# Bias and weight of a category in one row: one transfer and one ring in a gathered adaLN product

### What is the reference?

```python
h = einsum('bsd,bdh->bsh', x, W[cat]) + b[cat][:, None, :]
a_scale = max(abs(h), axis=-1) + 1e-8
a_quant = round(clip(h / a_scale * 127, -128, 127))
w_scale = mean(abs(weight)) + 1e-8
w_quant = clip(round(weight / w_scale), -1, 1)
out = x + einsum('bsi,oi->bso', a_quant, w_quant) * (w_scale * a_scale / 127)
```

### What was edited?

The host lays the bias, repeated for 128 partitions, behind each weight row, so that a row has 10 KB in place of 8 KB. One transfer brings both into one ring of 4 slots, and ScalarE seeds from the last 512 columns of a slot. The bias transfers and the bias ring go. The load into a slot now also waits for the seed of the last step that used the slot. The table's column for the bias offset holds the offset in the wider ring; ScalarE and VectorE read it for their splits too. The first category still comes in five transfers.

```diff
-    W_RING, BIAS_RING, XT_RING, Q_RING, STAT_RING = 4, 8, 4, 4, 4
+    W_RING, XT_RING, Q_RING, STAT_RING = 4, 4, 4, 4
...
-        w_raw = sb("w_raw", [P, W_RING * W_FREE])
+        w_raw = sb("w_raw", [P, W_RING * W_ROW])
-        bias = sb("bias", [P, BIAS_RING * H])
...
-                        sp.wait_ge(w_lo_done, freed)
-                    sp.dma_start(w_raw[:, bass.ds(w_offset, W_FREE)],
-                                 cond_w[bass.ds(category, 1), :, :].rearrange("c p f -> (c p) f"),
+                        sp.wait_ge(w_lo_done, freed * PIECES)
+                        sp.sem_inc(raw_freed, 1)
+                        sp.wait_ge(bias_seeded, freed + 1)
+                    sp.dma_start(w_raw[:, bass.ds(raw, W_ROW)],
+                                 cond_wb[bass.ds(category, 1), :, :].rearrange("c p f -> (c p) f"),
                                  ).then_inc(w_loaded[n], 16)
-                    sp.dma_start(bias[:, bass.ds(bias_offset, H)],
-                                 cond_b[bass.ds(category, 1), :].to_broadcast([P, H])).then_inc(w_loaded[n], 16)
                 with sp.Else():
-                    sp.sem_inc(w_loaded[n], 32)
+                    sp.sem_inc(w_loaded[n], 16)
...
-            def seed(bias_offset, n):
-                act.activation(cond_ps[n % COND_BANKS][:, :], bias[:, bass.ds(bias_offset, H)],
+            def seed(raw, n):
+                act.activation(cond_ps[n % COND_BANKS][:, :], w_raw[:, bass.ds(raw + W_FREE, H)],
                                ACT.Copy).then_inc(bias_seeded, 1)
...
-                        act.activation(w_hi[:, bass.ds(at, PIECE)], w_raw[:, bass.ds(at, PIECE)],
+                        act.activation(w_hi[:, bass.ds(at, PIECE)], w_raw[:, bass.ds(raw + piece * PIECE, PIECE)],
...
-                        dve.tensor_tensor(w_lo[:, bass.ds(at, PIECE)], w_raw[:, bass.ds(at, PIECE)],
+                        dve.tensor_tensor(w_lo[:, bass.ds(at, PIECE)], w_raw[:, bass.ds(raw + piece * PIECE, PIECE)],
...
+    b_rows = np.broadcast_to(np.asarray(L0_cond_b)[:, None, :], (C, P, H))
+    wb_rows = np.concatenate([w_rows, b_rows], axis=2)
```

More of the change, by code:

```diff
@@ L20, with adaln_ffn @@
 ROUNDER = 1.5 * 2.0**23 + HALF_OFFSET
-NEW, W_OFFSET, BIAS_OFFSET, CATEGORY, XT_ELEMENT, ROWS_ELEMENT, OUT_ELEMENT, COLUMNS = 0, 1, 2, 3, 4, 5, 6, 8
-SEED_OFFSET, HI_NEW, HI_OFFSET, HI_COLUMNS = 0, 1, 2, 4
+NEW, W_OFFSET, RAW_OFFSET, CATEGORY, XT_ELEMENT, ROWS_ELEMENT, OUT_ELEMENT, COLUMNS = 0, 1, 2, 3, 4, 5, 6, 8
+SEED_OFFSET, HI_NEW, HI_OFFSET, HI_RAW, HI_COLUMNS = 0, 1, 2, 3, 4
 CAT_COLUMNS = 4
-def adaln_ffn(nc, x, x_t, itok, cond_w, cond_b, ffn_t, out):
+def adaln_ffn(nc, x, x_t, itok, cond_wb, ffn_t, out):
     B, S, D = x.shape
[L30 to L34, removed]
+    C, _, W_ROW = cond_wb.shape
+    O, KD = D, D // P
+    KH = ffn_t.shape[1] // O
+    H, W_FREE = KH * P, KD * KH * P
+    assert B == P and S == P and W_ROW == W_FREE + H
     U = 8
-    W_RING, BIAS_RING, XT_RING, Q_RING, STAT_RING = 4, 8, 4, 4, 4
+    W_RING, XT_RING, Q_RING, STAT_RING = 4, 4, 4, 4
     COND_BANKS, PS_RING = 4, 2
@@ L92, in adaln_ffn @@
         n_cats_below = sb("n_cats_below", [P, 1], I32)
-        slots = sb("slots", [P, 2], I32)
+        slots = sb("slots", [P, 1], I32)
         w_offset_col = sb("w_offset_col", [P, 1], BF16)
-        bias_offset_col = sb("bias_offset_col", [P, 1], BF16)
+        raw_offset_col = sb("raw_offset_col", [P, 1], BF16)
         table = sb("table", [1, B + W_AHEAD + STORE_BEHIND, COLUMNS], I32)
@@ L153, in adaln_ffn @@
         w_lo_done = sem("w_lo_done")
+        raw_freed = sem("raw_freed")
         bias_seeded = sem("bias_seeded")
@@ L181, in w_slot, with w_raw_slot @@
             return bounded(eng, new, 1), bounded(eng, offset, (W_RING - 1) * W_FREE)
+        def w_raw_slot(eng, step):
+            new, offset, raw = row_of(eng, step, NEW, 3)
+            return (bounded(eng, new, 1), bounded(eng, offset, (W_RING - 1) * W_FREE),
+                    bounded(eng, raw, (W_RING - 1) * W_ROW))
         def over_steps(eng, body):
@@ L201, in w_landed @@
         def w_landed(step, n):
-            return (step - n) * (32 // U) + (0 if n == 0 else 32)
+            return (step - n) * (16 // U) + (0 if n == 0 else 16)
         @block.sync
@@ L223, in load_rows, with load_w @@
                              x[bass.ds(element, 1), :, :].rearrange("a s d -> (a s) d")).then_inc(rows_loaded[n], 16)
-            def load_w(new, w_offset, bias_offset, category, n, freed):
+            def load_w(new, _, raw, category, n, freed):
                 new = bounded(sp, new, 1)
-                w_offset = bounded(sp, w_offset, (W_RING - 1) * W_FREE)
-                bias_offset = bounded(sp, bias_offset, (BIAS_RING - 1) * H)
+                raw = bounded(sp, raw, (W_RING - 1) * W_ROW)
                 category = bounded(sp, category, C - 1)
@@ L250, in _ @@
                 sp.dma_start(w_raw[:, k * H:(k + 1) * H],
-                             cond_w[bass.ds(category, 1), :, k * H:(k + 1) * H].rearrange("c p f -> (c p) f"),
+                             cond_wb[bass.ds(category, 1), :, k * H:(k + 1) * H].rearrange("c p f -> (c p) f"),
                              ).then_inc(w0_loaded[k], 16)
                 if k == 0:
-                    sp.dma_start(bias[:, 0:H], cond_b[bass.ds(category, 1), :].to_broadcast([P, H])
-                                 ).then_inc(bias0_loaded, 16)
+                    sp.dma_start(w_raw[:, W_FREE:W_ROW],
+                                 cond_wb[bass.ds(category, 1), :, W_FREE:W_ROW].rearrange("c p f -> (c p) f")).then_inc(bias0_loaded, 16)
             load_rows(element, 0)
@@ L273, in _ @@
                     sp.wait_ge(w0_lo_done, KD)
-                load_w(*row_of(sp, step, NEW, 4), step, None if step == W_RING else PIECES * (step - W_RING))
+                load_w(*row_of(sp, step, NEW, 4), step, step - W_RING)
             def body(r0, u, first, last):
@@ L290, in body @@
                 if not last or u + W_AHEAD < U:
-                    load_w(*row[0:4], (u + W_AHEAD) % U, (r + W_AHEAD - W_RING) * PIECES)
+                    load_w(*row[0:4], (u + W_AHEAD) % U, r + W_AHEAD - W_RING)
             over_steps(sp, body)
@@ L354, in act_row, with split_high @@
             def act_row(step):
-                _, (bias_offset, new, offset) = nc.values_load_multi_w_load_instructions(
-                    act_table[0:1, bass.ds(step, 1), 0:HI_OFFSET + 1].rearrange("a s c -> a (s c)"),
+                _, (seeded, new, offset, raw) = nc.values_load_multi_w_load_instructions(
+                    act_table[0:1, bass.ds(step, 1), 0:HI_RAW + 1].rearrange("a s c -> a (s c)"),
                     engines=[act.engine], skip_runtime_bounds_check_because=
                     "the table's entries are flags, and places in rings, when it is computed")
-                return (bounded(act, bias_offset, (BIAS_RING - 1) * H), bounded(act, new, 1),
-                        bounded(act, offset, (W_RING - 1) * W_FREE))
-            def seed(bias_offset, n):
-                act.activation(cond_ps[n % COND_BANKS][:, :], bias[:, bass.ds(bias_offset, H)],
+                return (bounded(act, seeded, (W_RING - 1) * W_ROW), bounded(act, new, 1),
+                        bounded(act, offset, (W_RING - 1) * W_FREE), bounded(act, raw, (W_RING - 1) * W_ROW))
+            def seed(raw, n):
+                act.activation(cond_ps[n % COND_BANKS][:, :], w_raw[:, bass.ds(raw + W_FREE, H)],
                                ACT.Copy).then_inc(bias_seeded, 1)
-            def split_high(new, offset, step, n):
+            def split_high(new, offset, raw, step, n):
                 with act.If(new > 0):
@@ L399, in _ @@
             table_ps = cond_ps[COND_BANKS - 1][0:1, :].rearrange("a (b c) -> a b c", c=CAT_COLUMNS)
-            act.activation(act_table[:, HI_AHEAD - SEED_AHEAD:HI_AHEAD - SEED_AHEAD + B, SEED_OFFSET], table_ps[:, :, BIAS_OFFSET],
+            act.activation(act_table[:, HI_AHEAD - SEED_AHEAD:HI_AHEAD - SEED_AHEAD + B, SEED_OFFSET], table_ps[:, :, RAW_OFFSET],
                            ACT.Copy).then_inc(act_table_done, 1)
-            act.activation(act_table[:, 0:B, HI_NEW:HI_OFFSET + 1], table_ps[:, :, NEW:W_OFFSET + 1],
+            act.activation(act_table[:, 0:B, HI_NEW:HI_RAW + 1], table_ps[:, :, NEW:RAW_OFFSET + 1],
                            ACT.Copy).then_inc(act_table_done, 1)
@@ L405, in _ @@
             for step in range(1, HI_AHEAD):
-                bias_offset, new, offset = act_row(step)
-                split_high(new, offset, step, step)
+                seeded, new, offset, raw = act_row(step)
+                split_high(new, offset, raw, step, step)
                 if step > HI_AHEAD - SEED_AHEAD:
-                    act.wait_ge(w_loaded[step - 1], 32)
-                    seed(bias_offset, step - 1)
+                    act.wait_ge(w_loaded[step - 1], 16)
+                    seed(seeded, step - 1)
             def move(step, n, first):
```

(25 more changed lines are left out.)

### What does the profiler show before the change?

The page is one execution under the profiler, slowest core; times in us unless marked ns, Lnnn a source line. Parts: engine busy times, 40 slices in busy tenths (PEclk is TensorE's granted clock), DMA queues, the critical chain, the costliest instruction groups (busy, mean ns, idle before and its releaser), DMA issues. The chain is left out here.

```text
span 528.5 us, 13752 instructions
## 1 busy us (share of the span) xinstructions
PE 506.0 (96%) x2584; PEld 359.5 (68%) x2585; DVE 366.8 (69%) x652; ACT 348.5 (66%) x504; POOL 305.1 (58%) x397
## 2 busy tenths in 40 slices
PE   4699999999999999999999999999999999999996
PEld 1477677777777666777777776777776667777773
DVE  3297864878667968856866768855978577565844
ACT  3376766777667657767756777757767576567642
POOL 3297654656556566655656556565666666555640
PEclk9799999999999999999999999999999999999999
DMA  5779998999999999999999999989999899899843
GB/s 163 254 290 321 366 324 300 375 384 330 316 338 362 362 334 418 371 322 379 363 305 336 327 358 391 371 301 325 406 345 373 282 391 341 314 319 322 320 152 126
DMA packets 71728, 172.76 MB, mean 327 GB/s; under 512 B 8096, under 2 KB 8224, under 8 KB 64800
## 3 DMA queue, kind: packets, MB, share of 16 engines
q1 hardware_dynamic: 71712, 172.59, 91.9%
HBM read 139.00 MB, written 33.55 MB: 326 GB/s over the span
## 5 line engine op out<-in xcount | busy, mean ns | idle before, releaser
L325 POOL TENSOR_TENSOR sb_xT_lo<-sb_xT_raw,sb_xT_hi 128x512 fp32r<-128x512 f32 x128 | 187.1, 1462 | 188.7 <-PE ps_cond L648 187.4
L646 PE MATMUL ps_cond<-sb_w_hi,sb_xT_hi 128*128 x512 | 223.7, 437 | 3.5 <-ACT ps_cond L363 2.4
L648 PE MATMUL ps_cond<-sb_w_hi,sb_xT_lo 128*128 x512 | 200.5, 392 | 0.0
L647 PE MATMUL ps_cond<-sb_w_lo,sb_xT_hi 128*128 x512 | 199.3, 389 | 0.0
L554 DVE TENSOR_REDUCE sb_absmax<-ps_cond 128x1 f32<-128x512 f32 x128 | 87.8, 686 | 130.7 <-PE ps_cond L648 129.0
L511 DVE TENSOR_TENSOR sb_w_lo<-sb_w_raw,sb_w_hi x106 | 140.3, 1363 | 1.9 <-ACT sb_w_hi L372 1.9
L614 PE MATMUL ps_y<-sb_ffnT,sb_aT 128*128 128x512 bf16 x512 | 131.5, 379 | 2.8 <-ACT sb_aT L417 2.7
L372 ACT ACTIVATE sb_w_hi<-sb_w_raw x106 | 106.2, 1050 | 40.1 <-DMA sb_bias<-cond_b 39.8
L436 ACT ACTIVATE sb_a_rounded<-ps_cond,sb_rounder,sb_a_inv 128x512 f32<-128x512 f32 x128 | 99.5, 777 | 43.1 <-DVE sb_a_inv L560 42.5
L646 PEld LDWEIGHTS ps_cond<-sb_w_hi,sb_xT_hi 128*128 128x128 f32 x512 | 96.6, 189 | 37.9 <-issue 9.6
L648 PEld LDWEIGHTS ps_cond<-sb_w_hi,sb_xT_lo 128*128 128x128 f32 x512 | 96.2, 188 | 21.9
(11 more groups left out here) (72 smaller groups left out, 38.0 us busy)
## 6 DMA issues: line engine op xcount, KB each, us to landing
sb_w_raw<-cond_w SPq DMA_DIRECT2D x53, 1024.0 KB, 6.9
sb_xT_raw<-x_t SPq DMA_DIRECT2D x128, 256.0 KB, 5.1
sb_x_rows<-x SPq DMA_DIRECT2D x128, 256.0 KB, 5.2
out<-sb_x_rows SPq DMA_DIRECT2D x128, 256.0 KB, 4.7
sb_bias<-cond_b SPq DMA_DIRECT2D x54, 256.0 KB, 7.7
sb_ffn_raw<-ffn_t SPq DMA_DIRECT2D x1, 1024.0 KB, 6.8
sb_w_raw<-cond_w SPq DMA_DIRECT2D x4, 256.0 KB, 7.2
sb_cat_row_i<-itok SPq DMA_DIRECT2D x1, 64.0 KB, 3.6
```

Of the source, the lines that this page charges most:

```text
L325: pool.tensor_tensor(xT_lo[:, m, :], xT_raw[:, m, :], xT_hi[:, m, :].bitcast(F32), ALU.subtract).then_inc(x_lo_done, 1)
L646: pe.matmul(ps_cond, x_hi_k, w_hi_k, start=False, stop=False, skip_group_check=True)
L647: pe.matmul(ps_cond, x_hi_k, w_lo_k, start=False, stop=False, skip_group_check=True)
L648: last_mm = pe.matmul(ps_cond, x_lo_k, w_hi_k, start=False, stop=(k == KD - 1), skip_group_check=True)
```

### What were the times without the change?

| what | value |
|---|---|
| time, median of 3 runs | 524.89 us (524.25 to 530.56) |
| profiled execution: its own time, its span | 530.25 us, 528.5 us |
| TensorE matmul busy | 506.0 us (96%) |
| VectorE, ScalarE, GpSimd busy | 366.8 us (69%), 348.5 us (66%), 305.1 us (58%) |
| packets of the DMA queue, as a share of 16 engines | 91.9% |
| moved | 172.76 MB, mean 327 GB/s |
| weights and biases issued in the loop | 53 of each, for 127 steps |

### Did it help?

The kernel now needs 1.1% less time.

The kernel after takes 521.58 us (median of 18 runs, 518.62 to 525.46), the kernel before in runs beside it 528.56 us (18 runs, 524.25 to 531.88): ratio 0.9892, 95% interval 0.9872 to 0.9913, that is 1.1% faster. (The quotient of the two medians is a little lower, 0.987; the text goes by the ratio, since the interval belongs to it.) The profiled execution took 525.46 us, the slowest of its 18, with a span of 523.7 us; that of before took 530.25 us with 528.5 us.

A forecast was written before the change was run, and what follows sets the result against it. TensorE was taken to bound the stretch from 40 to 480 us, leaving 5.3 us of gaps. From 524.9 us, 1.5 us of gaps taken back and 0.5 us for the new wait gave 523.9 us, range 520.5 to 528.

The forecast's parts named there:

- the start is not touched: Start and tail of the run: few or no weights are loaded there, so the change was given no effect.
- the joined transfer lands 0.7 us earlier: Loop loads: joined landing at about 7.6 us against 8.3 us after the weight's issue; 23 us of ScalarE's idle time.
- each issue cost the queue about 0.56 us: Sync queue, steps with a new category: 53 bias issues go, each having cost the queue about 0.56 us.
- TensorE's gaps in the loop are 5.3 us: TensorE, 40 to 480 us: busy 434.74 of 440.00 us, so better loading can return at most 5.3 us, 1.0%.
- The share of it, put at 1.5 us: TensorE's gaps from 40 to 480 us: about 1.5 of the 5.3 us are taken back.
- the new wait costs 0.5 us: Sync queue before a load: waiting for the seed ends some 0.2 us later in the step shown; perhaps 0.5 us in all.
- The strongest way to the other side: Successive new categories: loads held for seeds delay x tiles and stores; doubled TensorE gaps give 530 us; no separate chance given.

### Why was the prediction right on the side and wrong on the size?

The forecast was 523.9 us from 524.9 us, 0.2% faster, in a range of 520.5 to 528 us. Measured were 521.58 us and a ratio of 0.9892 (0.9872 to 0.9913). The side is right, but the gain is more than five times the forecast. That the time lies in the range is luck: the three runs behind the 524.9 us were quicker than the 18 later ones, whose median is 528.56 us, and from 524.9 us the measured ratio would have given 519.2 us, below the range.

The main cause of the gain is how weight and bias are fetched, in two parts, less what the joint ring costs; three single edits lead from the kernel before to the kernel after. First, each partition reads a bias row of its own where before 128 partitions read one row: with this alone, in the old rings and with the old issues, the ratio was 0.9914 (0.9915 from a tensor of its own), 0.85% faster, of which the start is 0.4%. Second, weight and bias go into one ring, whose load waits for the seed and whose offsets ScalarE and VectorE read besides the old ones: still with two transfers, the ratio rose to 0.9993, a loss of 0.8%. Third, one transfer in place of two brought it to 0.9892, a gain of 1.0%. What this last step gains is time of the sync queue, which then needs 3.61 us for a step with a new category in place of 4.15 us (4.14 us in the kernel before), less than the 3.85 us of TensorE: with one more table read on that queue, 0.40 us a step, and nothing else changed, the ratio rose from 0.9892 to 0.9962 (0.9931 to 0.9992), so most of the 1.0% was gone with the queue's time alone.

Point by point:

- That the start is not touched was the first step that failed. The diff changes where the first bias comes from, and the prediction passed over it because few weights are loaded there. With own rows for the first bias alone the first product started at 18.46 us in place of 21.06 us, and the kernel took 526.35 us in place of 528.83 us (0.9963, 0.9939 to 0.9986). The term was left at 0 and measured 2.0 us by the ratio, 2.5 us by the medians. Put back alone in the kernel after, the repeated read delayed the first product only to 19.62 us from 18.76 us; why it costs less there is not shown.
- That the joined transfer lands 0.7 us earlier was wrong: it landed 8.3 us after its issue, where the pair landed 8.3 us after the weight's. What comes earlier is the issue: the sync queue, held up less, waits 29.7 us in all for finished results to store, where it waited 13.4 us before.
- That each issue cost the queue about 0.56 us was right, and its use was the step that failed in the loop. The prediction set it off against the wait for the seed within one step, and did not add up the queue's whole step. With 4.14 us a step against TensorE's 3.85 us the delay grows from step to step while new categories follow one another. ScalarE's 39.8 us of waits for the bias agree: they fell to 15.2 us, and came back to 39.5 us with the added 0.40 us a step.
- That TensorE's gaps in the loop are 5.3 us, and bound what can come back there, was not contradicted: of the gain, 5.7 us by the ratio and 7.0 us by the medians, the start is 2.0 to 2.5 us, which leaves about 3.7 to 4.5 us. The share of it, put at 1.5 us without a row behind it, was too small. Single profiles can't settle it: between 40 and 480 us TensorE was busy 434.74 us before, 435.60 us after, and 438.13 us in the kernel before with own rows for every bias, while executions of one kernel differ by 7 us.
- That the new wait costs 0.5 us, by ending some 0.2 us later in a step, was wrong in size and in the reading. Added alone to the kernel with own rows for every bias it moved the ratio from 0.9915 to 0.9969, about 0.5% or 2.8 us, with intervals that just touch. The seed that the prediction took, from 205.47 to 206.05 us, is not the one that the load at 205.89 us would wait for: that one had ended at 200.96 us. In the profile of the kernel after, the seed ended a wait of the sync queue only once, for 0.5 us. The price that the rows show is about 0.1 us of the queue's time a step (0.78 us from the rows' issue to the weight's in the step shown, 0.69 us before). At what the added table read cost, 0.7% for 0.40 us, that is an estimate of 0.2%; where the rest comes from is open.
- The strongest way to the other side, loads held for the seed so that the time grows to 530 us, did not come. The joint ring did cost time, 0.8%, and with two transfers it left nothing of the gain, but no load in the loop was seen held for a seed: in the profile of that kernel each seed waited for had ended at least 1.8 us before.

The Trainium skill ("DMA: Bandwidth & Descriptors", Rules for kernel authors) advises to coalesce many small transfers into one large one. One transfer was faster here too, though at 1024 and 256 KB the two are not small, and not because it lands sooner: the 1280 KB transfer lands no earlier than the pair did, and most of the gain is the sync queue's time.

What stays open is how own rows help in the loop. With the first bias alone from own rows the kernel took 526.35 us, with all of them 523.64 us, and the intervals of the two ratios just overlap. The median landing of the bias is 7.9 us in the one and 7.8 us in the other, and ScalarE's waits for it fall only from 32.5 to 29.0 us. With weight and bias in 10 KB rows and the old rings (523.54 us) they are 35.7 us. So this half per cent stands in the times and in no row that was read.

### What carries over to other kernels?

Add up what the issuing queue does in the longest kind of step, waits left out, and set it against the time of a step on the engine that bounds the loop; where it is longer, an issue saved can be worth more than its own place on the path, and a read put on that queue can cost as much, as the added table read did here (0.40 us a step, 0.7%). When transfers are joined, look at what the joint buffer must now wait for, and measure the joint buffer alone: here it took back 0.8%, though the wait hardly ever blocked. And try rows of its own for each partition where a repeated vector is loaded, above all on the way to the first product.

### What did the runs show of the hardware that was not expected?

Reading one 2 KB row 128 times went with a later landing of the transfers issued around it too. In the start the four weight pieces of 256 KB landed a median of 7.2 us after their issue with the repeated bias read among them, by the page of the kernel before:

```profile
sb_w_raw<-cond_w SPq DMA_DIRECT2D x4, 256.0 KB, 7.2
```

With the first bias from own rows, and nothing else changed, they and the bias took, by the view of DMA issues:

```profile
sb_w_raw<-cond_w SPq DMA_DIRECT2D x4, 256.0 KB, 4.7
sb_bias<-cond_b_rows SPq DMA_DIRECT2D x1, 256.0 KB, 4.5
```

The bytes and the number of transfers are the same in both. The size of this differs between kernels: with the repeated read put into the kernel after, the four pieces landed at a median of 5.5 us and the bias 5.3 us after its issue, where the five transfers of the kernel after landed at 4.9 us.
